# A megakernel of attention, experts and a linear mixer: the last group's low pass moved into the tail's first rounds, and fewer summed probability tiles in the last set of heads

### What is the reference?

```python
x = x + attn_a(layernorm(x))
x = x + ffn(layernorm(x))
x = x + attn_b(layernorm(x))
x = x + ffn(layernorm(x))

# attn_a, behind q, k, v with rotary
attn1, attn2 = causal_attn_pair(q1, k1, v1, v2), causal_attn_pair(q2, k2, v1, v2)
f1, f2 = rfft(attn1, axis=1), rfft(attn2, axis=1)
attn = irfft((f1 - lambda_full * f2) * filt, n=T)          # a low pass over time
attn = attn * rsqrt(mean(attn * attn, -1) + EPS) * rms_weight * (1 - LAMBDA_INIT)
return attn.reshape(B, T, E) @ Wout

# attn_b
Q, K, V = split(layernorm(X) * ln_w + ln_b @ W_in + b_in)
A = sum over time of cos_sim(rope(K)) * V
return (A * rope(Q)) @ W_out + b_out
```

### Which lines change?

The last group is left as `oT` when the attention block ends. Its turning stands at the start of the tail, its low pass in rounds 0 and 1, squares and root in round 2, the Newton steps in rounds 2 and 3, and its store behind the load of tile 5. Buffers that both blocks use are allocated once in a class `Late`, and there alias the tail's q, k, v, qT, sq and summed. The first two tiles' output products are plain 4-byte products of `aT` with `wo`, without the split of both into a rounded part and a rest; `wo` is scaled at the end of the attention block. The bias products go one by one into the start and rounds 1 and 2, the splitting of `W_in` goes to the starts of rounds and reads `W_in` unscaled (the scale is applied with the rounding and with the subtraction), the rotary table is loaded in four parts behind tiles 2 to 5, and `W_out` behind tile 8. In the last set of heads tiles 6 and 7 of the probabilities (GpSimd's sums) are multiplied with ones at once, and tiles 4, 8, 9, 10 and 11 at the end, so that VectorE adds nothing and GpSimd adds tile 5 alone in the second half.

```diff
@@ -173,21 +173,37 @@
     return x.rearrange("q (b p) t -> q p b t", p=2)[:, odd]
...
@@ -615,6 +632,14 @@
 TERMS = [[v for v in range(NV) if v not in ADDED and PU[2 * v][0] == h] for h in range(2)]
 
 
+AT_ONCE, AT_END = [6, 7], [4, 8, 9, 10, 11]
+
+
+def summed(n, v):
+
+    return v in ADDED and (n < SETS - 1 or v not in AT_ONCE + AT_END)
+
+
 def merge(many, few, weight):
 
...
@@ -658,7 +683,9 @@
             elif v % 2:
                 put(k, ("values", n, v - 1))
                 put(k, ("values", n, v))
-            if v in ADDED:
+            if n == SETS - 1 and v in AT_ONCE:
+                put(k, ("ones", n, v))
+            if summed(n, v):
                 put(k + ADD_LATER[ADDED[v][1]], ("add", n, v))
             if v in (NV // 3 - 1, NV - 1):
...
@@ -888,18 +909,29 @@
                 if PARTS.get(name, 1) - 1 in parts:
                     mm.then_inc(s_misc, 1)
 
+            def sum_of_tile(n, v, first, last):
+                t0 = first_query(v)
+                for head in range(GH):
+                    mm = nc.tensor.matmul(misc[head * 2 * D:(head + 1) * 2 * D, t0:HALF], ones[:],
+                                          tile_of(n, v)[:, head, t0:HALF], start=first, stop=last, skip_group_check=True)
+                return mm
+
             def denominators(n, h):
-                take(("den", n, h))
-                for v in TERMS[h]:
-                    t0 = first_query(v)
-                    if v in SUMS and SUMS[v][1]:
-                        engine, terms = SUMS[v]
-                        pe.wait_ge(s_add[engine], added(engine, n, terms[-1]))
-                    for head in range(GH):
-                        mm = nc.tensor.matmul(misc[head * 2 * D:(head + 1) * 2 * D, t0:HALF], ones[:],
-                                              tile_of(n, v)[:, head, t0:HALF], start=(v == TERMS[h][0]),
-                                              stop=(v == TERMS[h][-1]), skip_group_check=True)
+                terms = AT_END if (n, h) == (SETS - 1, 1) else TERMS[h]
+                if terms is not AT_END:
+                    take(("den", n, h))
+                for v in terms:
+                    if v in SUMS:
+                        engine, others = SUMS[v][0], [x for x in SUMS[v][1] if summed(n, x)]
+                        if others:
+                            pe.wait_ge(s_add[engine], added(engine, n, others[-1]))
+                    mm = sum_of_tile(n, v, v == terms[0] and terms is not AT_END, v == terms[-1])
                 mm.then_inc(s_misc, 1)
...
@@ -1083,20 +1115,10 @@
                         shift_even(*x[1:])
                     elif x[0] == "square":
                         square(*x[1:])
-            g = NG - 1
-            for h in range(2):
-                square(g, h)
-            for h in range(2):
-                ch = Chain(dve, s_chain, Step(None, 0, 2), 6)
-                ch.n = 3 * h
-                dve.wait_ge(s_rs, 4 * g + 2 * h + 2)
-                dve.wait_ge(s_mread, order["square", g, h])
-                r = rs[:, half(h)]
-                ch.link(nc.vector.tensor_tensor(newton[:], r, r, ALU.mult))
-                ch.link(nc.vector.tensor_tensor(newton[:], newton[:], sq[:, half(h)], ALU.mult))
-                ch.link(nc.vector.scalar_tensor_tensor(newton[:], newton[:], 1.5, r, ALU.add, ALU.mult))
-                nc.vector.tensor_tensor(y[:, half(h)], y[:, half(h)], newton[:], ALU.mult).then_inc(s_att, 1)
-                dve.wait_ge(s_att, 2 * g + h + 1)
+            dve.wait_ge(s_ahead, 16 * (KC + 1 + GH + 2))
+            for c in range(KC):
+                nc.vector.tensor_scalar(wo[:, c], wo[:, c], small["rms"][:], 1.0 - LAMBDA_INIT, ALU.mult, ALU.mult)\
+                    .then_inc(s_fold, 1)
 
         @block.scalar
...
@@ -1175,7 +1197,9 @@
                     if before >= 0:
                         bn, bv = before // len(PLAIN), PLAIN[before % len(PLAIN)]
                         act.wait_ge(s_pv, bn * NV + bv + 1)
-                        if bv in ADDED:
+                        if bn == SETS - 1 and bv in AT_ONCE:
+                            act.wait_ge(s_one, AT_ONCE.index(bv) + 1)
+                        elif bv in ADDED:
                             act.wait_ge(s_add[ADDED[bv][1]], added(ADDED[bv][1], bn, bv))
                         else:
...
@@ -1203,13 +1227,6 @@
                         norm(*x[1:])
                     elif x[0] == "shift":
                         shift_odd(*x[1:])
-            g = NG - 1
-            for h in range(2):
-                turned(g, h)
-            for h in range(2):
-                filtered(g, h)
-            for h in range(2):
-                root(g, h)
 
         @block.gpsimd
...
         s_aTh, s_aTl, s_hTl, s_wh, s_wl = (sem(n) for n in ("aTh", "aTl", "hTl", "wh", "wl"))
-        s_wout = sem("wout_in")
+        s_wout, s_rope = sem("wout_in"), sem("rope")
         s_w, s_st2, s_rr, s_r, s_grow, s_h2 = (sem(n) for n in ("w", "st2", "rr", "r", "grow", "h2"))
...
@@ -1537,22 +1559,30 @@
                       (w["down"][:, :, NH:NHL], a["router_w"].rearrange("(c p) e -> p c e", p=P)),
                       (w["tri"][:], a["c_tri"].rearrange("p (e f) -> p e f", e=NX)),
                       (w["up"][:], a["up_w"].rearrange("e i h -> (e i) h"))]
-            later = [(bout[:], a["b_out"].rearrange("(o n) -> o n", o=1).broadcast_to([P, E])),
-                     (bin_[:], a["b_in"].rearrange("(o n) -> o n", o=1).broadcast_to([P, 3 * E])),
-                     (rope[:], a["c_rope"].rearrange("(n p) (two e) -> p n two e", p=P, two=2))]
+            later = [(bin_[:], a["b_in"].rearrange("(o n) -> o n", o=1).broadcast_to([P, 3 * E])),
+                     (bout[:], a["b_out"].rearrange("(o n) -> o n", o=1).broadcast_to([P, E]))]
+            turns = a["c_rope"].rearrange("(n p) (two e) -> p n two e", p=P, two=2)
             assert (len(consts), len(later)) == (NCONST, NCONSTB)
             load_tile(0)
+            load_tile(1)
             for dst, src in consts:
                 sp.dma_start(dst, src, allow_slow_non_contiguous=True).then_inc(s_const, 16)
-            load_tile(1)
             for dst, src in later:
-                sp.dma_start(dst, src, allow_slow_non_contiguous=True).then_inc(s_constb, 16)
-            load_tile(2)
-            load_tile(3)
-            sp.wait_ge(s_wl, 2 * KC)
-            sp.dma_start(wout, a["W_out"].rearrange("(c p) n -> p c n", p=P)).then_inc(s_wout, 16)
-            for t in range(4, 2 * NT):
+                sp.dma_start(dst, src).then_inc(s_constb, 16)
+            for t in range(2, 2 * NT):
+                if t == TB:
+                    sp.wait_ge(s_fd, 16)
                 load_tile(t)
+                if t < 2 + NROPED:
+                    part = slice((t - 2) * TB // NROPED, (t - 1) * TB // NROPED)
+                    sp.dma_start(rope[:, part], turns[:, part]).then_inc(s_rope, 16)
+                if t == STORE_AFTER:
+                    sp.wait_ge(s_fa, 2)
+                    sp.dma_start(att_scr[B * G - 1], late.y).then_inc(s_fd, 16)
+                if t == TB:
+                    sp.wait_ge(s_wl, 2 * KC)
+                    sp.wait_ge(s_bias, 3)
+                    sp.dma_start(wout, a["W_out"].rearrange("(c p) n -> p c n", p=P)).then_inc(s_wout, 16)
 
         @block.tensor
...
@@ -1578,12 +1608,37 @@
                               skip_group_check=True)
                 mm.then_inc(s_col, 1)
 
-            pe.wait_ge(s_fold2, 1)
-            for c in range(KC):
-                for n, b in enumerate((b0, b1, tq)):
-                    mm = mmul(b[:], lnbb[:, c], win[c][:, n * E:(n + 1) * E], start=(c == 0),
+            def half_turn(h):
+                for i in range(4):
+                    mm = nc.tensor.transpose(half_bank[h][:, i * P:(i + 1) * P],
+                                             late.oT[:, (4 * h + i) * P:(4 * h + i + 1) * P], ident[:])
+                mm.then_inc(s_ft, 1)
+
+            def half_low(h):
+                pe.wait_ge(s_fn, 4)
+                for j in range(TB):
+                    off = (h * HALF - j * P) % T
+                    mmul(half_bank[h][:], late.onb[:, j], late.far[:, off:off + HALF], start=(j == 0), stop=(j == TB - 1),
+                         skip_group_check=True)
+                for j, col, t0, cnt in near_windows(h):
+                    mm = mmul(half_bank[h][:, t0:t0 + cnt], late.onat[:, j], late.near[:, col:col + cnt], start=False,
+                              stop=True, skip_group_check=True)
+                mm.then_inc(s_fl, 1)
+
+            def half_square(h):
+                pe.wait_ge(s_fs, 2 * h + 2)
+                mmul(half_bank[h][:], late.headsum[:], half_sq[h], start=True, stop=True).then_inc(s_fq, 1)
+
+            def bias(n):
+                if n == 0:
+                    pe.wait_ge(s_fold2, 1)
+                if n == 2:
+                    pe.wait_ge(s_fe, 2)
+                for c in range(KC):
```

(164 more changed lines are left out.)

74 lines of the change are left out of this document (43 added, 31 removed).

### Where does the old version spend its time?

The page is one execution under the profiler, slowest core; times in us unless marked ns, Lnnn a source line. Parts: engine busy times, 40 slices in busy tenths (PEclk is TensorE's granted clock), DMA queues, the critical chain, the costliest instruction groups (busy, mean ns, idle before and its releaser), DMA issues. The chain is left out here.

```text
span 1317.1 us, 20652 instructions
## 1 busy us (share of the span) xinstructions
PE 1146.1 (87%) x7513; PEld 633.5 (48%) x7528; DVE 837.4 (64%) x1431; ACT 613.6 (47%) x1000; POOL 809.6 (61%) x588
## 2 busy tenths in 40 slices
PE   6999868897798898898998989985569999999995
PEld 5888523343243343333432433423248887777552
DVE  6885375657447646655566566422757887877785
ACT  4443135665566576576565655662412232222221
POOL 2102357789879698698797896793015777666211
PEclk9999978999899999899999989996879999999997
DMA  7332421121131212202202130040422122212431
GB/s 270 117 108 103 110 69 43 31 70 63 46 65 57 72 50 65 65 25 65 65 25 66 37 101 15 1 145 0 161 89 72 65 73 77 76 64 72 160 113 41
DMA packets 69908, 99.16 MB, mean 75 GB/s; under 512 B 12336, under 2 KB 35760, under 8 KB 69808
## 3 DMA queue, kind: packets, MB, share of 16 engines
q1 hardware_dynamic: 60976, 74.77, 19.2%
q0 software_dynamic: 4224, 14.68, 2.9%
q10 hardware_dynamic: 4608, 8.39, 1.7%
HBM read 64.25 MB, written 33.55 MB: 74 GB/s over the span
## 5 line engine op out<-in xcount | busy, mean ns | idle before, releaser
L1058 DVE TENSOR_REDUCE nm<-score 128x1 f32<-128x640 f32 (+6 forms) x352 | 349.3, 1026 | 273.6 <-PE score L949 222.1
L1240 POOL TENSOR_TENSOR base<-base,plain 128x2048 f32<-128x2048 f32 (+2 forms) x80 | 311.5, 3893 | 16.0 <-ACT plain L1182 6.2
L1182 ACT ACTIVATE plain<-score 128x1024 f32<-128x1024 f32 (+3 forms) x288 | 207.7, 736 | 113.3 <-PE score L965 57.6
L960 PE MATMUL score<-q,k 98*128 98x512 bf16 (+7 forms) x768 | 196.7, 342 | 52.9 <-ACT plain L1182 21.5
L1182 ACT ACTIVATE base<-score 128x1024 f32<-128x1024 f32 x96 | 97.6, 1024 | 74.9 <-PE score L965 53.8
L960 PEld LDWEIGHTS score<-q,k 98*128 98x128 bf16 (+1 forms) x768 | 55.4, 100 | 155.9 <-DVE nm L1058 59.5
L978 PE MATMUL acc<-plain,vg 128*32 128x512 f32 (+3 forms) x1152 | 115.6, 475 | 4.8 <-ACT plain L1182 4.7
L944 PE MATMUL score<-k,q 48*128 48x512 bf16 (+3 forms) x512 | 69.9, 352 | 18.3 <-DVE nm L1058 18.2
L1564 PE MATMUL m_b<-m_winh,m_hTh 128*128 128x512 f32 x192 | 83.5, 435 | 0.0
L1564 PE MATMUL m_b<-m_winh,m_hTl 128*128 128x512 f32 x192 | 75.9, 395 | 0.0
L1564 PE MATMUL m_b<-m_winl,m_hTh 128*128 128x512 f32 x192 | 75.8, 395 | 0.0
(11 more groups left out here) (220 smaller groups left out, 2506.1 us busy)
## 6 DMA issues: line engine op xcount, KB each, us to landing
q<-piece_scratch SPq DMA_DIRECT2D x192, 64.0 KB, 2.7
k<-piece_scratch SPq DMA_DIRECT2D x192, 64.0 KB, 2.2
piece_scratch<-n_pieces SPq DMA_DIRECT2D x16, 384.0 KB, 3.0
piece_scratch<-pieces POOLq DMA_DIRECT2D x8, 768.0 KB, 4.0
n_x1in<-in_query SPq DMA_DIRECT2D x16, 256.0 KB, 3.7
v_scratch<-n_v ACTq DMA_DIRECT2D x16, 256.0 KB, 2.2
vg<-v_scratch SPq DMA_DIRECT2D x8, 512.0 KB, 4.6
att_scratch<-y SPq DMA_DIRECT2D x8, 512.0 KB, 3.0
```

The source lines that it names most:

```text
L960: mm = nc.tensor.matmul(score[k % RING][:, x, t0:HALF], kst[n % SLOTS][c, first + x, j * P:(j + 1) * P], qst[n % SLOTS][c, first + x, h * ...
L1058: nc.vector.tensor_reduce(out, src, AX.X, ALU.max, negate=True).then_inc(s_max, 1)
L1182: nc.scalar.activation(tile_of(n, v)[:, first:first + 2, t0:HALF], score[k % RING][:, :, t0:HALF], ACT.Exp)\
L1240: nc.gpsimd.tensor_tensor(total, total, tile_of(n, v)[:, :, t0:HALF], ALU.add)\
```

### How fast was the old version?

| | us |
|---|---|
| time, median of 3 runs | 1314.81 (1314.25 to 1316.34) |
| the profiled execution's own time | 1318.97 |
| its span in the trace | 1317.1 |
| TensorE busy | 1146.1 (87%) |
| VectorE busy | 837.4 (64%) |
| GpSimd busy | 809.6 (61%) |
| ScalarE busy | 613.6 (47%) |

### Faster or slower?

Change in run time: -2.7%.

| | before | changed |
|---|---|---|
| time, median | 1315.57 us (4 runs) | 1279.55 us (4 runs, 1278.28 to 1282.58) |
| ratio, 95% interval | | 0.9734 [0.9713, 0.9755] |
| ratio, measured again on another call | | 0.970 [0.9684, 0.9716], 1275.73 us |
| span of the profiled execution | 1317.1 us | 1278.0 us |

What follows compares the result with a forecast made beforehand. No engine was taken to bound the kernel where the change acts: a chain, with TensorE busy 13.7 of 29.3 us. 29 + 7 - 1.5 = 34.5 us gained, so 1280.5 us, range 1273 to 1291.

Steps and rivals of the forecast that it cites:

- The sum: Whole kernel: 29 us for the chain plus 7 for the sums minus 1.5 given back, 34.5 us gained, so 1280.5 us.
- the large term: From the last oT to the tail's first instruction: the last group's chain is removed, 29 us gained.
- The chain, 29 us: Between oT and the tail: turning, low pass, root, Newton steps, store and its wait leave; the tail starts right behind oT.
- The sums, 7 us: End of attention: without three sums the last exponential runs at about 889 instead of 897.3 and denominators wait less; 7 us.
- The tail's front, x(0) at 11 and x(1) at 19: Tail's start: first two products no longer wait for bias products and weight folding; x(0) 11 not 18.7, x(1) 19 not 27.
- x(4) at 66 us, 1.5 later than before: Tail rounds 0 to 3: VectorE's Newton chains stand in series, so x(4) at 66 instead of 64.6; 1.5 us given back.
- The way to the other side: Rounds 1 to 3: low pass, roots and late constant serialise at half clock, costing 40 us, 1319 us; slower given 0.02.

### Why was the prediction right in its time, and wrong in the tail's first rounds?

In this part x(s) is VectorE's add behind the output product of tile s, counted from the tail's first instruction.

**The main cause.** Before the change the last group's turning, low pass, squares, roots, Newton steps and store ran alone: 29.4 us from oT to the tail's first instruction, with TensorE busy for 13.7 of them; after it the tail starts 1.0 us behind oT. With everything else of the change kept but this chain put in series again, the kernel took 1297.41 us (the kernel before 1316.09 in the same call) against 1278.7 (the median of the changed kernel's eight runs): about 19 of the 36 to 40 us are the chain leaving the path, and that is the largest part. With the earlier sums alone put back it took 1284.39 us, 6 to 9 us more, and the stretch to oT went back from 21 to 26.6 us. The rest, about 13 us before x(0) by the traces, is the front of the tail and of the chain, and the two bias products in it are the larger part: with all three at the front x(0) came 17.5 us behind the tail's start instead of 9.7 to 10.6, and the kernel took 1283.11 us, 4 to 7 us more. What the plain first products, the later folding and the two banks are worth one by one was not tested.

**The sum.** The prediction added 29 us for the chain and 7 for the sums and took 1.5 back, 34.5 in all. The two traces have 28.4, 5.5 and, for the tail, 5.2 gained, 39.1 in all; the medians moved by 36.0 and 39.8. The time forecast, 1280.5 us, was within 1 us of the first measurement and 4.8 from the second. That closeness is partly luck. Against the traces the terms erred by -0.6 (chain), -1.5 (sums) and +6.7 (tail), and the forecast gain was 4.6 us short; the first measurement hides most of it, because the profiled execution of the kernel before took 3.4 us more than the median. What was not luck is the large term.

**The chain, 29 us: right.** It could be read off one stretch, since nothing else ran in it. Less right was to take it for the price of the moved work. In series in the changed kernel it costs only 24.6 us at x(0). Moved into the rounds, it takes back 2.1 us of that up to x(4) and 2.9 behind it (1.8 of them before x(9), the rest within the scatter).

**The sums, 7 us: right in the mechanism, a little too large.** The forecast was that three sums fewer free the last exponential and the denominators. The sum that held the last exponential until 897.2 was GpSimd's last one, of tile 7, and not its second to last, as the forecast had it; it is among the three that left. The exponential was to come at about 889 instead of 897.3; it came at 893.05. The stretch was worth 5.5 us, and 6.3 in the run with the sums put back beside its neighbour. What was missed is, by the trace, the work on TensorE: the ones products of tiles 6 and 7, 1.4 us each, stand between the scores that the last exponentials wait for (the last one waited 0.48 us for scores, no longer for GpSimd). The denominators at the end, for which the forecast left open 1 us more or less by the clock, took 3.2 us where they had taken 4.1.

**The tail's front, x(0) at 11 and x(1) at 19: right within some 2 us.** They came at 9.7 and 16.9 us. Of the reason given, the bias products and foldings that left the front, the bias products are shown by the run that put them back; the foldings were not parted.

**The step that failed: x(4) at 66 us, 1.5 later than before, because VectorE's Newton chains stand in series in the rounds.** x(4) came at 57.1, 7.5 us earlier than before; x(4) was off by 9: 3 us of this stood at x(2) already (28.0, not 31), and 6 came in the two rounds behind it, for which the forecast had 19 and 16 us and which took 14.4 and 14.6. They are not lengthened by the whole Newton chains: product 3 (the output product of tile 3) does not wait for them. Its operand `m_aTl` is made a round earlier, and TensorE runs it beside them, as the timeline of the changed kernel shows:

```profile
939.27 0.69 DVE L1792 TENSOR_TENSOR m_v<-m_q 128x512 f32<-128x512 f32 x1
...
939.77 0.47 PE L1594 MATMUL m_bw<-m_woh,m_aTh 128*128 128x512 f32 x1
...
939.99 1.67 DVE L1793 TENSOR_TENSOR m_v<-m_v 128x512 f32<-128x512 f32 x1
...
941.69 0.69 DVE L1794 SCALAR_TENSOR_TENSOR m_v<-m_v,m_q 128x512 f32<-128x512 f32 x1
...
942.39 0.40 PE L1594 MATMUL m_bw<-m_wol,m_aTh 128*128 128x512 f32 x1
942.42 0.69 DVE L1795 TENSOR_TENSOR m_qT<-m_qT,m_v 128x512 f32<-128x512 f32 x1
...
943.14 0.69 DVE L1826 TENSOR_TENSOR m_hTl<-m_t,m_hTh 128x512 fp32r<-128x512 f32 x1
...
943.75 0.68 DVE L1745 TENSOR_TENSOR m_aTl<-m_aT,m_aTh 128x512 fp32r<-128x512 f32 x1
...
944.35 0.68 DVE L1804 TENSOR_TENSOR m_x<-m_bw,m_xin 128x512 f32<-128x512 f32 x1
```

Product 3 ended at about 942.8, and x(3) followed at 944.35, so the Newton steps and two subtractions held it up by 1.6 us, not by their whole 3.8. Another 1.2 us lie before the product: it began 9.9 us behind x(2), and 8.7 us in the run without squares, roots and Newton steps. Leaving out squares, roots and Newton steps while the low pass stayed brought x(4) forward by 3.4 us; that is their price in the rounds. It is not free, and it goes on: from x(4) to x(9) the changed kernel takes 73.5 us, as do three further traces with the Newton steps in rounds 2 and 3, and the kernel before 71.8, 1.7 us less. (Up to the end the two traces differ by 2.4 us, 319.0 against 316.65, but that stretch scatters from 317.0 to 320.1 among four traces with the same code there.) The changed kernel's round behind x(4) takes 15.0 us, with TensorE waiting 1.4 us for VectorE's `m_k`, and the rounds behind it 14.6, where the kernel before has five rounds of 14.4 (and 14.6 only from the tenth on). The three further traces with the Newton steps there go at 14.6 at once too, and the three without them start at 14.3. Why the slower rounds last, and why all kernels fall to 14.6 later, was not settled.

**The way to the other side** was that low pass, roots and a late constant would line up in rounds 1 to 3 at half clock, for 40 us (which with the forecast time make 1320.5 us, not the 1319 named). The clock in those rounds had been 0.83, 0.75 and 1.00 of full speed before, not half. One of its parts is there, small: in round 3 GpSimd waited for the last part of the rotary table until 950.70, 1.5 us behind the variance that it was to turn into a root. The clock went the other way, to 1.00 in all three.

**Not foreseen: the work that was moved pays for itself in clock.** Rounds 0 and 1 of the kernel before ran at granted clocks of 0.60 and 0.83, between the levels of 1.2 and 2.4 GHz, with TensorE busy for 5.0 of 8.2 and 6.2 of 9.9 us. With the low pass in the gaps TensorE was busy throughout, at a clock of 1.00, and the same round trips of VectorE and GpSimd hid it: 7.24 and 11.06 us.

```profile
954.57:962.75 8.18, 4.98 (x18) 4.19 (x19) 4.75 (x10) 1.10 (x2) 0.56 (x1) 0.60 0.20 65
962.75:972.62 9.87, 6.22 (x27) 4.89 (x26) 4.93 (x18) 1.90 (x6) 0.55 (x1) 0.83 0.48 162
```

These are the two rounds in the kernel before (window, length, busy us and instructions of TensorE, weight loads, VectorE, ScalarE and GpSimd, then the granted clock). In the changed kernel with low pass, squares, roots and Newton steps left out they took 8.94 and 12.32 us at clocks of 0.81 and 0.86, with the low pass put back alone 7.24 and 11.05 at 1.00. So 7 us of matrix work at full speed made the rounds 2.9 us shorter. This agrees with the Trainium skill (TensorE: Matmul & The Clock Gate, "The HAM clock gate"), where the throttled state is the default and activity releases it. The bias products went the same way: with all three at the front, the rounds that the other two had filled ran at clocks of 0.86 and 0.77 and got slower, not faster (12.3 and 14.7 us instead of 11.1 and 14.4).

### What carries over to other kernels?

When a chain of small steps stands alone between two stages, price it by the wall time of its stretch, but price its new home by what each engine waits for there: only an operand that is made after the moved work is delayed by it. Matrix work that fills a gap of TensorE between other products can cost less than nothing (here two rounds became 2.9 us shorter by it), because the gap also costs the clock; so spread one-off products (here bias products and a low pass) over the first rounds of a pipeline rather than ahead of it. And look at the rounds behind the moved work: here the Newton steps moved into two rounds went on costing, 1.7 us in the five rounds behind them.

### What did the runs show of the hardware that was not expected?

- Removing 16 bf16 and 24 4-byte matrix instructions of 7 us from two rounds made them 2.9 us longer (30.9 against 28.0 us up to x(2)), with the granted clock at 0.81 and 0.86 instead of 1.00.
- A switch of ScalarE's function table took 1.28 us from the instruction before to the one behind, with no more than 0.03 us beside it: the load for the roots began 0.02 us behind the last read of round 2 and the logarithm followed it at once.

```profile
932.16 0.20 ACT L1425 ACTIVATION_READ_ACCUMULATOR m_we<-m_hl,m_top 128x1 f32 x1
932.38 1.28 ACT L1916 ACT_TABLE_LOAD   x1
933.68 0.63 ACT L1920 ACTIVATE m_q<-m_v 128x512 f32<-128x512 f32 x1
```

- Of the eight Newton operations of VectorE, 0.69 us each, two were stretched in the changed kernel: one took 1.67 us (the row at 939.99 above) beside an add of GpSimd of 1.68 us from 939.43, another 1.12 us beside one of 1.13 us. The same two sizes, 1.65 to 1.67 and 1.10 to 1.12 us, stand in all four traces with the Newton steps in rounds 2 and 3, and each of the eight stretched operations ended 0.54 to 0.56 us behind the end of GpSimd's add, as if it had waited for it; an operation that had begun before the add kept its 0.69 us. With nothing running on GpSimd, in the kernel before and with the chain in series, all eight took 0.69 us. This is read from coincidences in time; no run changed GpSimd's adds alone.
